# Filler products on TensorE in the gaps of the second layer's serial part

## The chip, the cores and the metric

The kernel runs on the 8 cores of one Trainium2 chip. Each core computes the output of one tile of 128 tokens and exchanges nothing with the others. The metric is the device time of the slowest core, in microseconds (us), lower is better.

## What is computed

Two transformer layers over x (2 sequences of 512 tokens, width 128), both with a cross-attention to a context of 77 rows, 16 heads of width 8, and a mixture of 8 experts with hidden width 512 of which each token takes 2. All is fp32. The reference, cut to the second layer, in which the change lies:

```python
x = _layernorm(x + _attn(x, x, x, ..., True), ln1_g, ln1_b)            # self-attention, causal
x = _layernorm(x + _attn(x, encoder_output, encoder_output, ..., False), ln2_g, ln2_b)  # cross-attention
x = _layernorm(x + _moe(x, router_w, router_b, e_w1, e_b1, e_w2, e_b2), ln3_g, ln3_b)

def _attn(q_in, k_in, v_in, ...):
    Q, Kp, V = (q_in @ wq + bq), (k_in @ wk + bk), (v_in @ wv + bv)     # reshaped to 16 heads of 8
    a = softmax(Q Kp^T / sqrt(HD));  return (a V) @ wo + bo
def _moe(x, ...):
    p = softmax(x @ rw + rb); top 2 of p, softmaxed again, are the weights of 2 experts
    out = sum_e weight_e * (gelu(x @ w1_e + b1_e) @ w2_e + b2_e)
```

## The kernel before

Every core holds its own sequence: four tiles of 128 tokens in the first layer, of which the first is its own. In the second layer only that own tile has queries (`q_tiles` gives 1 for attentions 2 and 3), so the work from the end of the self-attention on is 128 tokens wide and each step needs the one before it.

The whole program is a list of steps in the string `ORDER` (lines 92 to 126), unrolled by `plan()`. Each engine (TensorE, VectorE, ScalarE, GpSimd, SyncE) walks the same list and issues its own part of each step, so the list sets the order on every engine; semaphores make a step wait for what it needs. Steps are named by kind, attention (0, 1 in the first layer, 2 and 3 in the second), half or group. The kinds of the part in question, with the line at which TensorE's part lies:

- `av` (724): probabilities times values into the PSUM tile `ps_o`, two steps per group of heads
- `oev`: ScalarE copies `ps_o` out (535); `otr` (732): its transpose, which VectorE divides by the sums (974, 980)
- `aturn` (548, in the helper `turn_tiles`): transpose of the attention's result, which ScalarE copies to `aT` (498)
- `oproj` (745): the output projection; VectorE adds the residual (987)
- `norma`, `normb`, `normc`: the layer norm, all on VectorE (855 to 879)
- `turn` (548): transpose of the normed tokens, copied by ScalarE (493)
- `qproj` (592): the query projection of 2 times 128 columns, split by ScalarE (474) and VectorE (890) into a high and a low part
- `max` (646): scores of all heads for the row maxima, reduced by VectorE (938); `mcols` (954, 955) and `mt` (655) put them into the queries
- `unit` (694): scores again, exponentials on ScalarE (517)
- `route` (753): the router; `fc1` (798) and `fc2` (809): the two products of an expert, gelu on ScalarE (527)

`PSUM` has three ring banks for the small products, two wide tiles `ps_sc` for `unit` and `fc1`, and `ps_o` for `av`. At its start TensorE computes 20 products of the identity with itself into `ps_o` (line 554, `WARM_UP`), before any input has come. An fp32 product of 128 by 128 shows as two records in the trace, a transpose as one.

```python
            for _ in range(WARM_UP):
                pe.matmul(ps_o[:, 0:128], ident[:, :], ident[:, :], start=True, stop=True)
```

Of the kernel before, what the change touches and what calls it, by code (L numbers as in the profile page):

```python
# [80 lines left out]
def consumer(s):  # L81
# [36 lines left out]
    max 2 0 0 *10; max 2 0 1; mcols 2 0 0; max 2 0 1; mt 2 0 0; kproj 2 1 1; max 2 0 1 *2; unit 2 0 0 *2;  # L118
    max 2 0 1 *6; wload *3; max 2 0 1 *2; mcols 2 0 1; cvproj 1; unit 2 0 0 *2; mt 2 0 1; vproj 2; ckproj 1;
    unit 2 0 1 *2; av 2 0 0; unit 2 0 1; av 2 0 0; oev 2 0 0; unit 2 0 1; av 2 0 1 *2; oev 2 0 1; otr 2 0 0;  # L120
    otr 2 0 1; aturn 2 0; oproj 2 0; norma ln1; normb ln1; normc ln1; resid 3 0; turn ln1; qproj 3 0 0; max 3 0 0 *2;
    mcols 3 0 0; mt 3 0 0; qproj 3 0 1; unit 3 0 0 *2; max 3 0 1 *2; mcols 3 0 1; av 3 0 0; oev 3 0 0; mt 3 0 1;
    unit 3 0 1 *2; av 3 0 1; oev 3 0 1; otr 3 0 0; otr 3 0 1; aturn 3 0; oproj 3 0; norma ln2; normb ln2; normc ln2;
    resid 4 0; turn ln2; route 1 0; rsoft 1 0; fc1 1 0 *2; rgate 1 0; fc1 1 0 *2; fc2 1 0 *2; fc1 1 0 *2; fc2 1 0;
    fc1 1 0; gturn 1 0; fc2 1 0 *2; gbias 1 0; fc1 1 0; fc2 1 0 *3; norma ln3; normb ln3; final
"""

# [34 lines left out]
def build(nc, x_in, ctx_in, watt_in, cols_in, rows_in, mask_in, w_in, b2_in, out):  # L162
# [6 lines left out]
    with ctx:  # L169
        def sb(name, shape, dt=f32):  # L170
            return ctx.enter_context(nc.sbuf_tensor(name, shape, dt))
# [5 lines left out]
        ident = sb("ident", [128, 128])  # L177
# [54 lines left out]
        ps_o = ctx.enter_context(nc.psum_tensor("ps_o", [128, HT * 128], f32))  # L232
# [312 lines left out]
        def _(pe):  # L545
# [9 lines left out]
            for s in PLAN:  # L555
                if s in RING or s in EARLY:
                    bank = bank_of(s)
                    bank_written = signals(s)[0]
                    if s in RING and RING[s] >= BANKS:
                        pe.wait_ge(done[RING[s] % BANKS], RING[s] // BANKS)  # L560
                if s[0] == "turn":
                    n = s[1:]
                    if n[0] == "ctx":
                        pe.wait_ge(xhat_ready, ORD[("normc",) + n] + 1)
# [47 lines left out]
                elif s[0] == "cvproj":  # L612
# [5 lines left out]
                              start=True, stop=True).then_inc(bank_written, 1)  # L618
                elif s[0] == "max":
# [7 lines left out]
                    if is_self(a):  # L627
# [6 lines left out]
                        else:  # L634
# [3 lines left out]
                            if m % (2 * GH) == 0:  # L638
# [4 lines left out]
                                      start=False, stop=True).then_inc(bank_written, 1)  # L643
# [52 lines left out]
                elif s[0] == "av":  # L696
# [17 lines left out]
                    for b, (g, kb) in enumerate(blocks):  # L714
                        for j in range(GH):
# [6 lines left out]
                            else:  # L722
                                vals, pr = vc_aug[a // 2][:, head, :], probs[0:SE, j % 2, b * nq:(b + 1) * nq]
                            ins = pe.matmul(ps_o[R * j:R * (j + 1), 0:nq], vals, pr, start=g == 0 and kb == 0,  # L724
                                            stop=g == 1 and kb == last)
# [13 lines left out]
                elif s[0] == "oproj":  # L739
# [3 lines left out]
                    for t in range(q_tiles(a)):  # L743
                        c = queries(a, h).start + t * 128
                        ins = pe.matmul(bank[:, t * 128:(t + 1) * 128], aT[:, c:c + 128], watt[a][:, W_O:W_O + 128],  # L745
                                        start=True, stop=True)
# [15 lines left out]
                elif s[0] == "gbias":  # L762
# [3 lines left out]
                    for t in range(HT if L == 0 else 1):  # L766
                        c = (h * HT + t) * 128
                        ins = pe.matmul(bank[:, t * 128:(t + 1) * 128], combT[:, c:c + 128], b2[:, L, :],
                                        start=True, stop=True)
# [30 lines left out]
                elif s[0] == "fc2":  # L800
# [5 lines left out]
                    for i in range(HT if L == 0 else 1):  # L806
                        for c in range(NC):
# [3 lines left out]
                                            start=c == 0, stop=c == NC - 1)  # L811
# [4 lines left out]
        def _(dve):  # L816
# [12 lines left out]
            for s in PLAN:  # L829
# [52 lines left out]
                elif s in SPLIT:  # L882
# [5 lines left out]
                    for n, (c, w, bias, _) in enumerate(split_parts(s)):  # L888
                        def rest(dst, r=slice(0, 128)):
                            return dve.scalar_tensor_tensor(dst, bank[r, c:c + w], cols[r, bias:bias + 1],  # L890
                                                            hi_part[i % HI_PARTS][r, c:c + w].bitcast(f32), ALU.add, ALU.subtract)

                        if s[0] == "kproj":
                            a, gp, kh = s[1:]
                            ks = slice(kh * 256, (kh + 1) * 256)
                            ins = rest(k_st[gp][:, n, ks] if a == 0 else k1[:, 2 * gp + n, ks])
                        elif s[0] == "ckproj":
                            ins = rest(kc[s[1]][:, n, :])
                        elif s[1] == 2:
                            for j in range(GH):  # L900
                                rj = slice(R * j, R * (j + 1))
                                ins = rest(q1_m[rj, 2 * s[3] + n, j, :], rj)
                        else:
                            a, h, gp = s[1:]
                            ins = rest(q[a][:, 2 * gp + n, queries(a, h)])
# [262 lines left out]
```

## Time and profile before

| | |
|---|---|
| device time, median of 3 runs | 271.22 us (270.87 to 272.21) |
| span of the profiled execution, slowest core (core 1) | 268.9 us |
| what lies around that span, against the median | 2.3 us |
| spans of the 8 cores | 266.5 to 268.9 us |
| TensorE matmul busy | 220.7 us (82%), 1691 records |
| TensorE weight load busy | 177.0 us (66%) |
| VectorE busy | 170.0 us (63%) |
| ScalarE busy | 130.0 us (48%) |
| GpSimd busy | 44.7 us (17%) |
| mean granted TensorE clock, core 1 | 0.891 |

The page gives no time of its own for the profiled execution beside the span of its cores; the 2.3 us are the median of the runs less that span. Busy shares are means over stages with different limits. The granted clock is a share of 2.4 GHz: 1.00 is 2.4 GHz, 0.50 is 1.2 GHz.

### The profile page before, as it was taken

The numbers are of one execution on the slowest core, as the hardware profiler recorded it, in microseconds if no ns is written. First come the engines' busy times: TensorE is split into PE (matmuls) and PEld (weight loads), VectorE is DVE, ScalarE is ACT, GpSimd is POOL, SyncE is SP. The second block draws the span as 40 slices with busy tenths as digits, with TensorE's granted clock in tenths as the row PEclk, the third lists the DMA queues.
The fourth block names the chain that finished last, engine by engine and source line by source line (L and its number), as shares of the span: only waits on it lengthen the run. The fifth ranks groups of instructions, "written<-read, shape, count | busy, mean of one in ns | idle before, by whom it ended". The sixth has DMA issues, their size and how long they took to land. (4 is left out here: it accounts for less than half of the span.)

```text
span 268.9 us, 4677 instructions; the slowest of 8 cores (266.5 to 268.9 us)
## 1 busy us (share of the span) xinstructions
PE 220.7 (82%) x1691; PEld 177.0 (66%) x1691; DVE 170.0 (63%) x520; ACT 130.0 (48%) x245; POOL 44.7 (17%) x67
## 2 busy tenths in 40 slices
PE   0389697999999998798999999999699925647791
PEld 0389343757766755476899999999678614427791
DVE  7986999899876297585551346564679153345225
ACT  2019400646677846447955676802146711405950
POOL 8920637550000031001000000000000610001000
PEclk9999955799999999979999999999869965555999
DMA  6910785520000002000110233722000000000000
GB/s 162 271 37 0 162 207 165 155 97 0 4 0 2 0 5 98 0 2 0 49 52 4 73 112 89 203 75 78 1 0 2 2 0 0 0 2 2 0 0 10
DMA packets 7390, 14.26 MB, mean 53 GB/s; under 512 B 883, under 2 KB 1736, under 8 KB 7368
## 3 DMA queue, kind: packets, MB, share of 16 engines
q1 hardware_dynamic: 7368, 13.97, 18.4%
q8 instruction: 13, 0.21, 0.4%
q14 instruction: 9, 0.07, 0.1%
HBM read 12.86 MB, written 0.07 MB: 48 GB/s over the span
## 5 line engine op out<-in xcount | busy, mean ns | idle before, releaser
L517 ACT ACTIVATE P<-ps_sc 128x1024 f32<-128x1024 f32 (+2 forms) x46 | 43.6, 986 | 36.5 <-PE ps_sc L694 36.3
L933 DVE TENSOR_REDUCE m_raw<-ps_ring 128x1 f32<-128x512 f32 (+1 forms) x96 | 52.0, 594 | 5.2 <-PE ps_ring L632 2.7
L527 ACT ACTIVATE P<-ps_sc,cols 128x256 f32<-128x256 f32 (+1 forms) x96 | 33.7, 449 | 22.8 <-PE ps_sc L796 19.4
L809 PE MATMUL ps_ring<-w,P 128*128 128x128 f32 x320 | 38.2, 275 | 0.0
L809 PEld LDWEIGHTS ps_ring<-w,P 128*128 128x128 f32 x320 | 36.9, 192 | 0.2
L632 PE MATMUL ps_ring<-k_m,q 128*128 128x512 f32 x64 | 28.9, 547 | 2.1 <-DMA k_m<-k_st 1.6
L1061 DVE SCALAR_TENSOR_TENSOR x<-ps_ring,comb,x 128x128 f32<-128x128 f32 x39 | 12.2, 347 | 28.9 <-PE ps_ring L809 27.4
L474 ACT ACTIVATE hi_part<-ps_ring,cols 128x256 fp32r<-128x256 f32 (+2 forms) x40 | 18.0, 524 | 20.5 <-PE ps_ring L581 10.0
L632 PEld LDWEIGHTS ps_ring<-k_m,q 128*128 128x128 f32 x64 | 13.7, 226 | 12.4 <-DVE m_raw L933 7.4
L724 PE MATMUL ps_o<-P,v_aug 128*32 128x256 f32 (+1 forms) x384 | 21.5, 349 | 0.2 <-ACT P L517 0.2
L694 PE MATMUL ps_sc<-q,k_m 128*128 128x256 f32 x128 | 21.2, 295 | 0.0
L694 PEld LDWEIGHTS ps_sc<-q,k_m 128*128 128x128 f32 x128 | 18.6, 194 | 3.7 <-ACT P L517 1.1
L794 PE MATMUL ps_sc<-mT_hi,w_hi 128*128 128x256 f32 x64 | 19.2, 301 | 0.1
L443 POOL TENSOR_SCALAR kc_m<-kc,cols 128x312 fp32r<-128x312 f32 x8 | 8.4, 1066 | 64.0 <-DVE kc L890 64.0
L796 PE MATMUL ps_sc<-mT_hi,w_lo 128*128 128x256 f32 x64 | 18.1, 283 | 0.0
L795 PE MATMUL ps_sc<-mT_lo,w_hi 128*128 128x256 f32 x64 | 18.0, 282 | 0.0
L554 PE MATMUL ps_o<-ident 128*128 128x128 f32 x40 | 6.8, 351 | 11.4 <-DVE ident_r L828 11.4
L724 PEld LDWEIGHTS ps_o<-P,v_aug 128*32 128x32 f32 x384 | 9.9, 109 | 7.5 <-issue 2.5
L554 PEld LDWEIGHTS ps_o<-ident 128*128 128x128 f32 x40 | 6.6, 264 | 11.4 <-DVE ident_r L828 11.4
L890 DVE SCALAR_TENSOR_TENSOR q<-ps_ring,cols,hi_part 128x256 fp32r<-128x256 f32 (+1 forms) x18 | 7.3, 449 | 10.4 <-ACT hi_part L474 10.0
L641 PE MATMUL ps_ring<-mask_r,ident_r 128*128 128x256 f32 x32 | 11.6, 379 | 2.4 <-DVE k_m L890 2.4
L890 DVE SCALAR_TENSOR_TENSOR k_m<-ps_ring,cols,hi_part 32x128 fp32r<-32x128 f32 (+1 forms) x24 | 9.1, 392 | 6.1 <-ACT hi_part L474 5.2
(149 smaller groups left out, 392.1 us busy)
## 6 DMA issues: line engine op xcount, KB each, us to landing
w<-in_w SPq DMA_DIRECT2D x24, 256.0 KB, 3.6
watt<-in_watt SPq DMA_DIRECT2D x4, 512.0 KB, 5.0
w_raw<-in_w SPq DMA_DIRECT2D x8, 256.0 KB, 3.5
k_m<-k_st SPq DMA_DIRECT2D x8, 128.0 KB, 2.5
rows<-in_rows SPq DMA_DIRECT2D x1, 896.0 KB, 8.7
watt<-in_watt SPq DMA_DIRECT2D x4, 128.0 KB, 4.7
w_raw<-in_mask SPq DMA_DIRECT2D x2, 256.0 KB, 8.7
x<-in_x SPq DMA_DIRECT2D x1, 256.0 KB, 3.1
```

Source lines behind the costliest of these rows:

```text
L474: ins = act.activation(hi_part[i % HI_PARTS][:, c:c + w], bank[:, c:c + w], ACT.Identity, bias=col(bias + low[0]), scale=col(low[1]))
L517: act.activation(P[t % PRING][0:p, :, 0:w], ps_sc[t % 2][0:p, :, 0:w], ACT.Exp, scale=float(HD) ** -0.5, **hidden_keys).then_inc(wide_done, 1)
L527: ins = act.activation(dst, src, ACT.Gelu, bias=col(COL_B1 + (L * E + e) * NC + c))
L632: pe.matmul(bank[:, :], q[a][:, 2 * gp + g, q0 + t * 128:q0 + (t + 1) * 128], k_m[:, 2 * gp + g, j, :], start=True, stop=True).then_inc(ba ...
L694: ins = pe.matmul(sc[0:p, jj, i * nq:(i + 1) * nq], keys, q[a][:, g, qs], start=True, stop=True)
L724: ins = pe.matmul(ps_o[R * j:R * (j + 1), 0:nq], vals, pr, start=g == 0 and kb == 0, stop=g == 1 and kb == last)
L794: pe.matmul(dst, w_hi[e][:, m], mT_hi[:, n], start=True, stop=False)
L795: pe.matmul(dst, w_hi[e][:, m], mT_lo[:, n], start=False, stop=False)
L796: ins = pe.matmul(dst, w_lo[e][:, m], mT_hi[:, n], start=False, stop=True)
L809: ins = pe.matmul(bank[:, i * 128:(i + 1) * 128], hidden(P[t % PRING], L, c)[:, i * 128:(i + 1) * 128], w, start=c == 0, stop=c == NC - 1)
L890: return dve.scalar_tensor_tensor(dst, bank[r, c:c + w], cols[r, bias:bias + 1], hi_part[i % HI_PARTS][r, c:c + w].bitcast(f32), ALU.add, ...
L933: dve.tensor_reduce(m_raw[i % 2][:, t, g, j:j + 1], bank[:, 0:S if a == 0 else S // HALVES], AX.X, ALU.max).then_inc(bank_done, 1)
```

## The change

A new kind of step, `heat n`, stands at ten places of the list, in the part of the second layer from the end of the self-attention to the router. TensorE alone acts on it: it issues n products of the identity with itself into `ps_o`, the same product as in the warm-up, with no wait and no signal; nobody reads them. The ten steps hold 3, 2, 13, 3, 7, 6 and then 3, 2, 13, 3 products, 55 in all, or 110 records. Nothing else moves.

```diff
@@ -118,10 +118,10 @@
     max 2 0 0 *10; max 2 0 1; mcols 2 0 0; max 2 0 1; mt 2 0 0; kproj 2 1 1; max 2 0 1 *2; unit 2 0 0 *2;
     max 2 0 1 *6; wload *3; max 2 0 1 *2; mcols 2 0 1; cvproj 1; unit 2 0 0 *2; mt 2 0 1; vproj 2; ckproj 1;
     unit 2 0 1 *2; av 2 0 0; unit 2 0 1; av 2 0 0; oev 2 0 0; unit 2 0 1; av 2 0 1 *2; oev 2 0 1; otr 2 0 0;
-    otr 2 0 1; aturn 2 0; oproj 2 0; norma ln1; normb ln1; normc ln1; resid 3 0; turn ln1; qproj 3 0 0; max 3 0 0 *2;
-    mcols 3 0 0; mt 3 0 0; qproj 3 0 1; unit 3 0 0 *2; max 3 0 1 *2; mcols 3 0 1; av 3 0 0; oev 3 0 0; mt 3 0 1;
-    unit 3 0 1 *2; av 3 0 1; oev 3 0 1; otr 3 0 0; otr 3 0 1; aturn 3 0; oproj 3 0; norma ln2; normb ln2; normc ln2;
-    resid 4 0; turn ln2; route 1 0; rsoft 1 0; fc1 1 0 *2; rgate 1 0; fc1 1 0 *2; fc2 1 0 *2; fc1 1 0 *2; fc2 1 0;
+    otr 2 0 1; heat 3; aturn 2 0; heat 2; oproj 2 0; heat 13; norma ln1; normb ln1; normc ln1; resid 3 0; turn ln1; heat 3; qproj 3 0 0;
+    heat 7; max 3 0 0 *2; heat 6; mcols 3 0 0; mt 3 0 0; qproj 3 0 1; unit 3 0 0 *2; max 3 0 1 *2; mcols 3 0 1; av 3 0 0; oev 3 0 0; mt 3 0 1;
+    unit 3 0 1 *2; av 3 0 1; oev 3 0 1; otr 3 0 0; otr 3 0 1; heat 3; aturn 3 0; heat 2; oproj 3 0; heat 13; norma ln2;
+    normb ln2; normc ln2; resid 4 0; turn ln2; heat 3; route 1 0; rsoft 1 0; fc1 1 0 *2; rgate 1 0; fc1 1 0 *2; fc2 1 0 *2; fc1 1 0 *2; fc2 1 0;
     fc1 1 0; gturn 1 0; fc2 1 0 *2; gbias 1 0; fc1 1 0; fc2 1 0 *3; norma ln3; normb ln3; final
 """
 
@@ -558,7 +558,11 @@
                     bank_written = signals(s)[0]
                     if s in RING and RING[s] >= BANKS:
                         pe.wait_ge(done[RING[s] % BANKS], RING[s] // BANKS)
-                if s[0] == "turn":
+                if s[0] == "heat":
+
+                    for _ in range(s[1]):
+                        pe.matmul(ps_o[:, 0:128], ident[:, :], ident[:, :], start=True, stop=True)
+                elif s[0] == "turn":
                     n = s[1:]
                     if n[0] == "ctx":
                         pe.wait_ge(xhat_ready, ORD[("normc",) + n] + 1)
```

On TensorE, from the end of the self-attention to the query projection's maxima. Before (the rows are line, operation, tile written and tiles read, shape, repeats):

```order
L732 MATMUL ps_ring<-ident,o_sb 128x128 x2
L548 MATMUL ps_ring<-ident,a_tok 128x128
L745 MATMUL ps_ring<-watt,aT 128x128
L548 MATMUL ps_ring<-ident,xhat 128x128
L592 MATMUL ps_ring<-qcT,watt 128x128 x2
L646 MATMUL ps_ring<-kc_m,q 128x312 x2
L655 MATMUL ps_ring<-ident_r,m_cols 128x128 x2
```

and with the change, from right behind the same two transposes on (lines of the code behind the inserted branch are higher by 4):

```order
L564 MATMUL ps_o<-ident 128x128 x3
L548 MATMUL ps_ring<-ident,a_tok 128x128
L564 MATMUL ps_o<-ident 128x128 x2
L749 MATMUL ps_ring<-watt,aT 128x128
L564 MATMUL ps_o<-ident 128x128 x13
L548 MATMUL ps_ring<-ident,xhat 128x128
L564 MATMUL ps_o<-ident 128x128 x3
L596 MATMUL ps_ring<-qcT,watt 128x128 x2
L564 MATMUL ps_o<-ident 128x128 x7
L650 MATMUL ps_ring<-kc_m,q 128x312 x2
L564 MATMUL ps_o<-ident 128x128 x6
L659 MATMUL ps_ring<-ident_r,m_cols 128x128 x2
```

Six steps of fillers (L564) stand between the same real products, `otr`, `aturn`, `oproj`, `turn`, `qproj`, `max` and `mt`; behind that the order is as before until the cross-attention's end.

On TensorE, from the last transposes of the cross-attention (L732) to the first expert. Before:

```order
L732 MATMUL ps_ring<-ident,o_sb 128x128 x2
L548 MATMUL ps_ring<-ident,a_tok 128x128
L745 MATMUL ps_ring<-watt,aT 128x128
L548 MATMUL ps_ring<-ident,xhat 128x128
L753 MATMUL ps_ring<-cols,mT 128x8
L798 MATMUL ps_sc<-mT,w_1_0 128x128 x4
```

and with the change:

```order
L736 MATMUL ps_ring<-ident,o_sb 128x128 x2
L564 MATMUL ps_o<-ident 128x128 x3
L548 MATMUL ps_ring<-ident,a_tok 128x128
L564 MATMUL ps_o<-ident 128x128 x2
L749 MATMUL ps_ring<-watt,aT 128x128
L564 MATMUL ps_o<-ident 128x128 x13
L548 MATMUL ps_ring<-ident,xhat 128x128
L564 MATMUL ps_o<-ident 128x128 x3
L757 MATMUL ps_ring<-cols,mT 128x8
L802 MATMUL ps_sc<-mT,w_1_0 128x128 x4
```

Four steps of fillers stand here, the last ahead of the router's product (L757); between L659 above and L736 here nothing is added.

## Rows read from the trace of the kernel before

**Rows 1.** The page, 40 equal slices of the span: PE busy, TensorE clock in tenths.
```profile
PE   0389697999999998798999999999699925647791
...
PEclk9999955799999999979999999999869965555999
```

**Rows 2.** Core 1, stretches: us, its length, PE busy (records), granted clock, DMA share, GB/s.
```profile
213.60:217.30 3.70, 2.25 (x37) 0.99 0.00 0
216.00:218.00 2.00, 0.84 (x3) 0.81 0.00 0
218.00:220.00 2.00, 0.00 (x0) 0.50 0.00 0
246.00:248.00 2.00, 2.00 (x11) 0.51 0.02 4
248.00:250.00 2.00, 1.65 (x14) 1.00 0.00 0
```

**Rows 3.** Core 7, one stretch, same columns.
```profile
219.00:245.00 26.00, 14.87 (x83) 0.50 0.00 1
```

**Rows 4.** Timeline, PE, 213 to 244 us: start, length, line, tiles, records, idle before.
```profile
213.65 1.08 PE L724 MATMUL ps_o<-P,v_aug 128*32 128x128 f32 x32 [0.20 <-ACT P L517]
...
216.23 0.30 PE L548 MATMUL ps_ring<-ident,a_tok 128*128 128x128 f32 x1 [0.71 <-DVE a_tok L980]
216.99 0.54 PE L745 MATMUL ps_ring<-watt,aT 128*128 128x128 f32 x2 [0.46 <-ACT aT L498]
220.81 0.45 PE L548 MATMUL ps_ring<-ident,xhat 128*128 128x128 f32 x1 [3.29 <-DVE xhat L879]
221.90 1.20 PE L592 MATMUL ps_ring<-qcT,watt 128*128 128x128 f32 x4 [0.64 <-ACT qcT L493]
224.77 0.60 PE L646 MATMUL ps_ring<-kc_m,q 128*128 128x312 f32 x1 [1.67 <-issue]
226.89 0.47 PE L655 MATMUL ps_ring<-ident_r,m_cols 128*128 128x128 f32 x2 [1.26 <-DVE m_cols L955]
227.15 1.18 PE L592 MATMUL ps_ring<-qcT,watt 128*128 128x128 f32 x4
...
235.17 1.08 PE L724 MATMUL ps_o<-P,vc_aug 77*32 77x128 f32 x16 [0.77 <-ACT P L517]
236.18 0.99 PE L732 MATMUL ps_ring<-ident,o_sb 128*128 128x128 f32 x2
237.89 0.45 PE L548 MATMUL ps_ring<-ident,a_tok 128*128 128x128 f32 x1 [0.71 <-DVE a_tok L980]
238.79 0.77 PE L745 MATMUL ps_ring<-watt,aT 128*128 128x128 f32 x2 [0.46 <-ACT aT L498]
242.85 0.45 PE L548 MATMUL ps_ring<-ident,xhat 128*128 128x128 f32 x1 [3.29 <-DVE xhat L879]
243.94 0.56 PE L753 MATMUL ps_ring<-cols,mT 128*128 128x8 f32 x2 [0.64 <-ACT mT L493]
```

**Rows 5.** Timeline, PE, the same shapes at the high clock elsewhere.
```profile
112.72 0.38 PE L646 MATMUL ps_ring<-kc_m,q 128*128 128x312 f32 x1 [0.18 <-issue]
...
205.28 0.34 PE L655 MATMUL ps_ring<-ident_r,m_cols 128*128 128x128 f32 x2
...
249.43 1.13 PE L798 MATMUL ps_sc<-mT,w 128*128 128x128 f32 x8 [0.35 <-ACT P L527]
```

**Rows 6.** Stretches, line 554 alone (the warm-up products), before and after 15.84 us.
```profile
11.40:15.84 4.44, 4.42 (x20) 1.00 0.59 167
15.84:18.05 2.21, 2.21 (x22) 1.00 0.00 0
```

**Rows 7.** Timeline, ACT, second layer's first experts.
```profile
248.14 1.14 ACT L527 ACTIVATE P<-ps_sc,cols 128x128 f32<-128x128 f32 x4 [0.34 <-PE ps_sc L798]
249.30 1.28 ACT L541 ACT_TABLE_LOAD   x1
```

**Rows 8.** Core 1, the stretch that gets no fillers: columns as in rows 2.
```profile
227.20:236.10 8.90, 6.72 (x58) 0.50 0.00 0
```


## Prediction

> **What bounds the kernel now.** I read the slices of the page first. TensorE (PE) is busy in eight or nine tenths of most slices up to the 32nd (about 215 us) and in two to six tenths of the four behind it, and its granted clock reads 5 just there [rows 1]. The reader is to see that this is the one long stretch in which the clock is low while PE has little to do.
>
> Then the stretches of core 1. Over 216 to 218 us the mean clock is 0.81, which for two levels of 1.00 and 0.50 puts the fall at 217.24 us; from 218 us it is 0.50; over 246 to 248 us it is 0.51, over 248 to 250 us 1.00, so it rose at about 247.96 us. Ahead of the fall PE was busy for 2.25 us of 3.70 [rows 2]. Some 31 us run at 1.2 GHz. The other cores do the same; core 7 stands for them [rows 3].
>
> Then PE's timeline in that stretch. It is a chain: every PE group has idle time before it, put down to VectorE or ScalarE, and those in turn wait for the group before [rows 4]. No engine is full here, so each nanosecond of a PE product counts, and so does each by which a filler is still running when its successor becomes ready. VectorE's layer norm (3.29 us of PE idle, twice) does not depend on TensorE's clock.
>
> **What the low clock costs.** The same shapes have rows at both levels. A transpose takes 0.45 us low (at 220.81) and 0.30 high (at 216.23) [rows 4]. `qproj`'s four records take 1.20 us low. At high, eight such records take 1.13 [rows 5]; with a pace of 0.11 us per record (below) four take 1.13 - 4 x 0.11 = 0.69. The first `max` product takes 0.60 low and 0.38 high, `mt` 0.47 and 0.34 [rows 4, 5]. `av` takes 1.08 us for 32 records at high and 1.08 for 16 at low [rows 4], so 16 cost 0.54 more when low.
>
> **What a filler costs.** Twenty products like it open the program, 40 records. The first 20 records took 4.44 us, the other 20 (22 in the row, as two reach over from before) 2.21 [rows 6]. The clock column says 1.00 for both, but the same record at half the pace is the other level, so the pace decides: 0.222 us per record low, 0.111 high, and the rise came 4.4 us after back-to-back identity products began. That also shows that products of the identity do raise the clock. A step of n fillers (2n records) takes at high 0.67 us for 3, 0.44 for 2, 2.89 for 13, 1.55 for 7, 1.33 for 6; at low twice that.
>
> **The room for it.** The next record can start one pace behind the one before, while a record's length holds the drain too (0.30 against 0.11 high, 0.45 against 0.22 low). So the room is the idle time before the next group plus about 0.2 us: 0.91, 0.66, 3.49, 0.84, 1.87 and 1.46 us for the six steps of the first set, from idle times of 0.71, 0.46, 3.29, 0.64, 1.67 and 1.26 [rows 4]. At high each fits (0.67, 0.44, 2.89, 0.67, 1.55, 1.33), so a filler costs nothing as long as the clock stays up; the cover is VectorE's and ScalarE's work between the products, and without it the 34 fillers would cost their 7.5 us. No semaphore is touched, no DMA is issued, and nothing else queues behind them but PE's own next product. `ps_o` has been copied out before the fillers write it (`otr` waits for that copy).
>
> **First set, clock held.** PE runs almost without a pause from the `av` steps to `mt 3 0 0`, and the clock was high at their start, so I take it to stay high. Saved: `oproj` about 0.1 (half of its 0.54 us is at high already), `turn` 0.15, `qproj` 1.20 - 0.69 = 0.51, first `max` 0.22 (the second is hidden behind VectorE's reduction), `mt` 0.13, the second `qproj` 1.18 - 0.69 = 0.49, and the next `max`, of the same shape, 0.22. Sum 1.8 us.
>
> **Then nine microseconds without fillers.** From the second `qproj` to the end of the last `av` PE was busy 6.72 us of 8.90 at low [rows 8]. At high this work is roughly half, some 3.4 us in about 7.5, thinner than the 2.25 of 3.70 us ahead of the old fall. So I expect the clock to fall in here, some 2 to 6 us behind the last filler, near `max 3 0 1` or the `unit` and `av` behind it. What is left there is worth between 0 (falls at once) and 1.1 us (never falls: `mt` 0.13, `av` 0.54, the transpose behind it 0.15, and an estimate of 0.3 for `unit`). The nearer end is 0; I take 0.2.
>
> **Second set, entered at low.** Three fillers take 1.33 us in a room of 0.91 + 0.03: `aturn` is 0.39 late. Two take 0.89 in 0.69: `oproj` 0.20 late. But PE is now dense from 236.18 us on, and the warm-up took 4.4 us of that to raise the clock, so it rises early in the 13 fillers. From 236.18 us to the end of `oproj`, 0.59 late, are 3.8 us; PE still pauses in them, so I take 1.3 us low rather than 0.7. With those (6 records) and 20 records at 0.111 they take 3.5 us in 3.49. Bounds: 0 late if it rises before them, 0.9 if 3 us are low (13.5 records plus 12.5 at 0.111 are 4.4 us). I take 0.1 late. From there all is high: `turn` saves 0.15, three fillers (0.67) fit into 0.84, `route` saves between 0 and 0.28, I take 0.1. In the experts ScalarE no longer waits 0.34 us for the second `fc1` [rows 7], since eight records take 1.13 us and not 1.7, less than one gelu group (1.14). Behind that the table load at 249.30 follows ScalarE alone, and the clock is high in both kernels. Set two: -0.39 - 0.20 - 0.1 + 0.15 + 0.1 + 0.34 = -0.1 us.
>
> **Sum.** 1.8 + 0.2 - 0.1 = 1.9 us. The profiled execution spans 268.9 us and becomes 267.0; with the 2.3 us around it that is 271.2, the median of the runs, to **269.3 us** (-0.7%). A difference within 0.5% (1.36 us) counts as none.
>
> **A rule that says more.** What stood before the fall: PE's idle gaps were 0.20 to 0.71 us, and the clock fell while `oproj` of 216.99 us ran, ahead of the 3.29 us pause [rows 2, 4]. The Trainium skill ("TensorE: Matmul & The Clock Gate", section "Why this matters for your kernels") advises against PE-idle gaps of microseconds between bursts, and ties the fall to an idle stretch. By that rule the clock would not fall between the two sets, where no gap is that long, and the sum would be that of the first rival. The trace disagrees with it at 217.24 us.
>
> **Rivals.**
> 1. *The clock stays high throughout.* Then the middle gives 1.1 instead of 0.2, `aturn` 0.15 and `oproj` 0.3 more, and the lateness of 0.69 is gone: 1.9 + 0.9 + 0.45 + 0.7 = 4.0 us, 267.2. For it: no long gap. Against it: the thin middle [rows 8] and the old fall [rows 2]. Chance 0.10.
> 2. *The fall comes right behind the last filler and the rise late.* The first set gives 1.4, the second is 0.9 late in the 13 fillers: about 0.8 us saved, 270.4. Since the slowest of eight cores counts and the moment differs by core, this is likelier than its mirror image. Chance 0.17.
> 3. *The second set never leaves the low clock.* The 13 fillers take 5.8 us in 3.5 (2.3 late), the last three 1.33 in 0.87 (0.46 late), with 0.39 and 0.20 before; nothing is regained in `turn`, `route` and `fc1`. That is 3.35 late against 2.0 gained: 1.3 us slower, 272.5. It decides if the clock is still low when the 13 end; each microsecond low inside them costs half a microsecond. Against it: the warm-up's rise after 4.4 us. Chance 0.08, half of it beyond 0.5%.
> 4. *Fillers neither hold nor raise the clock.* Then the first set is late too: 2.3 + 0.46 + (3.1 - 1.9) + (2.7 - 1.5) = 5.2, with the second 8.5 us slower, 279.7. Against it stand the identity products of the warm-up [rows 6]. Chance 0.04.
>
> My forecast has 0.61, with a range of its own of 268.6 to 270.0. Faster: 0.10 and most of 0.61, 0.67. Within 0.5%: the edge of the forecast, rival 2 and half of rival 3, 0.25. Slower: 0.08. The range runs from rival 1 to just past rival 2, 267.2 to 271.0, and leaves out rivals 3 and 4.
>
> **What would show it.** In the changed kernel's profile: clock 1.00 over 216 to about 227 us; `qproj` at about 0.7 us and not 1.2; `mt 3 0 0` about 1 us earlier against the last `av` of the self-attention; a fall between that and the end of the cross-attention; `aturn` and `oproj` of attention 3 with "L564" ahead of them and not VectorE or ScalarE; a rise within the 13 fillers; no ScalarE wait before the second gelu group. Wrong would be a clock that falls inside the first set, one that stays high through the middle, or `turn ln2` more than 0.3 us behind the layer norm's end.

## The result and the profile after

| | before | with the change |
|---|---|---|
| device time, median of 15 runs each | 270.87 us (269.94 to 272.37) | 268.99 us (267.46 to 270.21) |
| ratio | | 0.9922, 95% interval 0.9899 to 0.9945 |
| span, slowest core | 268.9 us (core 1) | 267.6 us (core 2) |
| TensorE matmul busy, records | 220.7 us, 1691 | 229.4 us, 1801 |
| mean granted TensorE clock of that core | 0.891 | 0.934 |

The change is faster by 0.78%. By the ratio that is 2.1 us, by the medians 1.9 us, where 1.9 us (269.3) were forecast. Here and below, executions in a slower state of the chip are left out, as that of 290.59 us of the kernel with 20 products for 13, in which four cores show a mean clock of 0.79 to 0.85.

The slices of the page, as [rows 1]: TensorE (PE) busy and its granted clock.

```profile
PE   0289698999999997798999999999689999597891
...
PEclk9999955699999999979799999999979999869999
```

The clock of the four slices from the 33rd on reads 9, 9, 8 and 6 where it read 6, 5, 5 and 5. PE is busy for 9, 9, 5 and 9 tenths of them, where it was 2, 5, 6 and 4. The stretches of core 2 (length, PE busy with the records, granted clock, DMA share, GB/s), as [rows 2]:

```profile
216.00:230.00 14.00, 12.30 (x97) 1.00 0.00 0
230.00:232.00 2.00, 0.97 (x19) 1.00 0.04 8
232.00:234.00 2.00, 1.30 (x8) 0.57 0.00 0
236.00:238.00 2.00, 2.00 (x10) 0.50 0.00 0
238.00:240.00 2.00, 2.00 (x15) 0.72 0.00 0
240.00:242.00 2.00, 2.00 (x19) 1.00 0.00 0
```

The clock is 1.00 up to 232.3 us (the mean of 0.57 over 232 to 234 us puts the fall there), low for 6.8 us, and back at 239.1 us (0.72 over 238 to 240 us): 7 low microseconds in place of 31. PE's timeline on that core, as [rows 4] (L564 are the fillers; the real products' lines are higher by 4 except L548):

```profile
214.74 1.08 PE L728 MATMUL ps_o<-P,v_aug 128*32 128x128 f32 x32 [0.19 <-ACT P L517]
...
218.38 3.07 PE L564 MATMUL ps_o<-ident 128*128 128x128 f32 x26
221.83 0.30 PE L548 MATMUL ps_ring<-ident,xhat 128*128 128x128 f32 x1 [0.38 <-DVE xhat L883]
221.97 0.83 PE L564 MATMUL ps_o<-ident 128*128 128x128 f32 x6
222.77 0.68 PE L596 MATMUL ps_ring<-qcT,watt 128*128 128x128 f32 x4
...
225.49 1.50 PE L564 MATMUL ps_o<-ident 128*128 128x128 f32 x12
227.03 0.34 PE L659 MATMUL ps_ring<-ident_r,m_cols 128*128 128x128 f32 x2
227.21 0.68 PE L596 MATMUL ps_ring<-qcT,watt 128*128 128x128 f32 x4
...
229.54 0.53 PE L650 MATMUL ps_ring<-kc_m,q 128*128 128x312 f32 x2 [0.88 <-issue]
...
231.45 0.34 PE L659 MATMUL ps_ring<-ident_r,m_cols 128*128 128x128 f32 x2 [0.81 <-DVE m_cols L959]
...
234.37 1.08 PE L728 MATMUL ps_o<-P,vc_aug 77*32 77x128 f32 x16 [0.77 <-ACT P L517]
235.38 0.99 PE L736 MATMUL ps_ring<-ident,o_sb 128*128 128x128 f32 x2
236.17 1.49 PE L564 MATMUL ps_o<-ident 128*128 128x128 f32 x6
237.45 0.42 PE L548 MATMUL ps_ring<-ident,a_tok 128*128 128x128 f32 x1
237.66 1.06 PE L564 MATMUL ps_o<-ident 128*128 128x128 f32 x4
238.52 0.63 PE L749 MATMUL ps_ring<-watt,aT 128*128 128x128 f32 x2
238.94 3.15 PE L564 MATMUL ps_o<-ident 128*128 128x128 f32 x26
242.44 0.30 PE L548 MATMUL ps_ring<-ident,xhat 128*128 128x128 f32 x1 [0.34 <-DVE xhat L883]
...
243.39 0.36 PE L757 MATMUL ps_ring<-cols,mT 128*128 128x8 f32 x2
```

All times below are counted from the start of the self-attention's last `av`, 214.74 us here and 213.65 us before. In the first set the fillers cost nothing: the 13 end before the norm does (0.38 us idle at 221.83), the transpose takes 0.30 us, `qproj` 0.68 (was 1.20). At the second set's start, at the low clock, the 3 fillers take 1.49 us and `aturn` follows without a pause, so it waited for them; so did `oproj`. Then 26 records take 3.15 us, and 0.34 us of idle time is left. ScalarE (start, length, line):

```profile
245.91 2.17 ACT L527 ACTIVATE P<-ps_sc,cols 128x128 f32<-128x128 f32 x8
248.09 1.28 ACT L541 ACT_TABLE_LOAD   x1
```

The eight gelus of the first two experts now run as one piece of 2.17 us, without the wait of 0.34 us of [rows 7].

### The profile page after: what moved, and what is told of

The parts are those of the page before. It is cut to its first block and busy times, and to the rows that moved or that the text cites. A ratio compares the mean times of both kernels' runs of the same rounds, so it can differ in the third digit from the quotient of the medians.

```text
span 267.6 us, 4897 instructions; the slowest of 8 cores (260.5 to 267.6 us)
## 1 busy us (share of the span) xinstructions
PE 229.4 (86%) x1801; PEld 187.6 (70%) x1801; DVE 169.5 (63%) x520; ACT 129.8 (49%) x245; POOL 44.7 (17%) x67
## 5 line engine op out<-in xcount | busy, mean ns | idle before, releaser
L728 PE MATMUL ps_o<-P,v_aug 128*32 128x256 f32 (+1 forms) x384 | 21.5, 349 | 0.2 <-ACT P L517 0.2
L698 PE MATMUL ps_sc<-q,k_m 128*128 128x256 f32 x128 | 21.5, 299 | 0.0
L798 PE MATMUL ps_sc<-mT_hi,w_hi 128*128 128x256 f32 x64 | 19.8, 310 | 0.0
L799 PE MATMUL ps_sc<-mT_lo,w_hi 128*128 128x256 f32 x64 | 18.7, 293 | 0.0
L800 PE MATMUL ps_sc<-mT_hi,w_lo 128*128 128x256 f32 x64 | 18.7, 292 | 0.0
L554 PE MATMUL ps_o<-ident 128*128 128x128 f32 x40 | 7.5, 376 | 11.4 <-DVE ident_r L832 11.4
L554 PEld LDWEIGHTS ps_o<-ident 128*128 128x128 f32 x40 | 7.3, 288 | 11.4 <-DVE ident_r L832 11.4
L564 PE MATMUL ps_o<-ident 128*128 128x128 f32 x110 | 15.1, 289 | 0.0
L564 PEld LDWEIGHTS ps_o<-ident 128*128 128x128 f32 x110 | 14.5, 208 | 0.0
```

What stands on the lines that cost most here:

```text
L698: ins = pe.matmul(sc[0:p, jj, i * nq:(i + 1) * nq], keys, q[a][:, g, qs], start=True, stop=True)
L798: pe.matmul(dst, w_hi[e][:, m], mT_hi[:, n], start=True, stop=False)
L799: pe.matmul(dst, w_hi[e][:, m], mT_lo[:, n], start=False, stop=False)
L800: ins = pe.matmul(dst, w_lo[e][:, m], mT_hi[:, n], start=False, stop=True)
```

## The experiments

To see a stretch apart from the rest, I took two lengths on every core of a profile: from the core's first PE record to the start of the last `av` of the self-attention (no kernel changes anything there, but for one named below), and from that start to the core's last instruction, the tail. Medians of eight cores, in us:

| kernel | tail | least to most | slowest core's span against before | ratio of the timed runs to before |
|---|---|---|---|---|
| before | 55.2 | 54.8 to 55.2 | | |
| the change | 52.9 | 52.1 to 53.5 | not on record | 0.9922 (0.9899 to 0.9945) |
| first set only | 53.3 | 52.9 to 53.5 | -1.9 | 0.9903 (0.9868 to 0.9938) |
| second set only | 54.9, again 54.8 | 54.7 to 55.1 | -0.4, again -0.4 | 0.9962 (0.9944 to 0.9981), again 0.9973 (0.9949 to 0.9996) |
| middle filled too | 51.3, again 51.3 | 51.3 to 51.3 | -4.2, again -3.9 | 0.9815 (0.9787 to 0.9843), again 0.9851 (0.9812 to 0.9890) |
| the same and one more gap | 51.3 | 51.3 to 51.4 | -4.0 | 0.9839 (0.9814 to 0.9864) |
| one column per filler | 60.1 | 59.9 to 61.8 | +6.5 | 1.0208 (1.0176 to 1.0240) |
| 20 for 13 | 53.7 | 53.6 to 54.4 | | one execution, 269.88 us |
| 3 for 13 | 53.5 | 52.1 to 54.9 | | one execution, 268.13 us |
| second set without its first two steps | 52.9 | 52.7 to 53.8 | | one execution, 269.65 us |

The fourth column is the span of the slowest core, in the mean over the executions, less the same of the kernel before. Its 95% intervals are 0.4 to 0.8 us to either side.

The part ahead of the tail lies between 198.4 and 203.3 us in these profiles, from core to core and execution to execution, more than most of these edits move. So the tails carry the mechanisms, and the timed ratios only say whether the whole follows.

The timed gains are larger than those of the tails, and the executions show where the rest lies. In the 74 executions of kernels with fillers, the time is 1.76 to 1.94 us above the span of the slowest core. In 45 executions of the kernel before it is 1.77 to 2.94 us above it, 2.1 to 2.4 us in the mean of each batch. So 0.3 to 0.6 us of each timed gain lies outside the cores' spans. No run shows why. The spans themselves moved as the tails did, within their intervals; only the one-column kernel's moved more, and there the slowest cores have a tail of 61.6 to 61.8 us.

**The first set alone.** The four steps of the second set are taken out:

```diff
-    ... otr 3 0 1; heat 3; aturn 3 0; heat 2; oproj 3 0; heat 13; norma ln2; normb ln2; normc ln2; resid 4 0; turn ln2; heat 3; route 1 0;
+    ... otr 3 0 1; aturn 3 0; oproj 3 0; norma ln2; normb ln2; normc ln2; resid 4 0; turn ln2; route 1 0;
```

> Only the first six steps of fillers (3, 2, 13, 3, 7, 6). Theory (the gain is TensorE products running at the high clock): the chain from the last av of the self-attention to mt 3 0 1 is 1.9 us shorter, as in the changed kernel, and what follows is as before, at the low clock to the first experts: 1.4 to 2.1 us faster than before, ratio about 0.993. Rival (the gain comes from the second set, since the experts begin at the high clock): less than 0.5 us faster.

Measured: `mt 3 0 1` stands 16.70 us behind the last `av` (median of the cores), as in the changed kernel, and 18.39 before. The tail is 1.9 us shorter, and so is the slowest core's span. The theory holds, the rival does not. The timed ratio is lower than the expected 0.993, which its interval holds, and it is no worse than the changed kernel's: the second set cannot be seen in the timed runs, only in the tail.

**The second set alone.** The first six steps are taken out and the last four stay.

> Only the last four steps (3, 2, 13, 3). Theory: they are entered at the low clock, aturn and oproj are 0.4 and 0.2 us late, turn, route and the second gelu group win back 0.15, 0.1 and 0.34: between 0.3 us slower and 0.5 us faster than before, ratio 0.999 to 1.001. Rival (each set is worth about half): 1 us faster, ratio 0.996.

> The kernel with the last four steps only, once more. The stretch that it changes was 0.34 us shorter in the profile, the timed runs 1.0 us. Theory (the excess is how the clock happened to fall in the 200 us ahead of the stretch, which the change does not touch): ratio nearer to 0.9987 than to 0.9962, 0.3 to 0.6 us. Rival (the second set saves something outside the stretch): 0.996 again.

Measured: `aturn` is late (2.07 us behind the start of the two `otr`, before 1.71), and the tail is 0.34 us shorter, the second time 0.43, inside the expected range. The timed ratios are not: 0.9962 is the rival's 0.996 and below the expected 0.999 to 1.001, and 0.9973 the second time is no nearer to 0.9987 than to 0.9962, though its interval holds both. The chance of the part ahead, which the theory named, does not seem to make the difference. The slowest core's span is shorter by 0.4 us both times, as the tail is, and the other 0.6 and 0.3 us lie outside the spans, as told above. So inside the kernel the second set alone is worth 0.3 to 0.4 us.

**The middle filled too.** Three more steps, which wait for `ps_o` to have been read where they must:

```diff
-    ... mt 3 0 0; qproj 3 0 1; unit 3 0 0 *2; max 3 0 1 *2; mcols 3 0 1; av 3 0 0; oev 3 0 0; mt 3 0 1;
-    unit 3 0 1 *2; av 3 0 1; ...
+    ... mt 3 0 0; qproj 3 0 1; unit 3 0 0 *2; warm 4; max 3 0 1 *2; mcols 3 0 1; av 3 0 0; oev 3 0 0; mt 3 0 1; warm 2;
+    unit 3 0 1 *2; warm 5; av 3 0 1; ...
...
-                if s[0] == "heat":
+                if s[0] in ("heat", "warm"):
+                    if s[0] == "warm" and s[1] != 4:
+                        pe.wait_ge(o_ready, ORD["oev", 3, 0, 0] + 1)
```

> All ten steps, and three more between them: 4 products behind the two units of group 0, 2 behind mt 3 0 1, 5 behind the two units of group 1. Theory: the clock stays at 1.00 from the self-attention to the end, the late aturn and oproj are gone, and mt, unit, av and the transposes run at high: 3.4 to 4.0 us faster than before, ratio about 0.987. Rival (the middle is set by ScalarE's exponentials and VectorE, so its clock is worth nothing, and more fillers only add delay): as the changed kernel, 2.1 us or less, ratio 0.992.

> The kernel with fillers in the middle too, once more. Its stretch was 3.9 us shorter, the timed runs 4.8 us. Theory (chance ahead of the stretch): ratio 0.9856, 3.9 us, within the noise. Rival (keeping the clock up saves something outside the stretch): 0.9815 again.

The stretches of core 7 and rows of its PE timeline (L565 are the fillers):

```profile
216.00:230.00 14.00, 12.63 (x114) 1.00 0.00 1
230.00:244.00 14.00, 11.77 (x107) 1.00 0.01 2
```

```profile
226.57 1.10 PE L565 MATMUL ps_o<-ident 128*128 128x128 f32 x8
...
229.69 0.68 PE L565 MATMUL ps_o<-ident 128*128 128x128 f32 x4
230.38 0.77 PE L699 MATMUL ps_sc<-q,kc_m 128*77 128x128 f32 x8
230.98 1.33 PE L565 MATMUL ps_o<-ident 128*128 128x128 f32 x10
232.24 0.65 PE L729 MATMUL ps_o<-P,vc_aug 77*32 77x128 f32 x16
...
233.51 0.83 PE L565 MATMUL ps_o<-ident 128*128 128x128 f32 x6
234.39 0.30 PE L548 MATMUL ps_ring<-ident,a_tok 128*128 128x128 f32 x1
...
238.89 0.30 PE L548 MATMUL ps_ring<-ident,xhat 128*128 128x128 f32 x1 [0.38 <-DVE xhat L884]
```

`av` takes 0.65 us and not 1.08, `aturn` starts 1.57 us behind the first `otr` and not 2.07, and all eight cores have the same tail of 51.3 us, 3.9 below before. The expected 3.4 to 4.0 us are met by the tail, and the rival falls: holding the clock through the middle is worth 1.6 us over the changed kernel, the second set's late steps with it. The timed ratio, 0.9815, is lower than the expected 0.987. Repeated it is 0.9851, and that interval holds both 0.9856 and 0.9815; the spans give 4.2 and 3.9 us. The kernel takes 266.06 and 266.59 us, and only the last one below, with one more gap filled, is as fast.

**One column per filler.** The same 55 products, cut to one column:

```diff
-                        pe.matmul(ps_o[:, 0:128], ident[:, :], ident[:, :], start=True, stop=True)
+                        pe.matmul(ps_o[:, 0:1], ident[:, :], ident[:, 0:1], start=True, stop=True)
```

> The same ten steps and the same 55 products, but each streams one column of the identity and not 128: the same number of instructions in the same places, the same breaks in TensorE's idle time, next to no streaming. Theory (the clock follows how much TensorE streams): the clock falls where it fell before and rises where it rose, no gain, ratio 1.000 with at most 0.1 % lateness. Rival (it is enough that TensorE's idle time is broken): the clock stays high in the first set and the time is as that of the changed kernel, 0.992.

Stretches and PE timeline of core 1:

```profile
217.30:222.30 5.00, 5.00 (x28) 0.52 0.00 0
224.90:227.60 2.70, 2.70 (x15) 0.50 0.00 0
```

```profile
217.28 5.32 PE L564 MATMUL ps_o<-ident 128*128 128x1 f32 x26
222.46 0.45 PE L548 MATMUL ps_ring<-ident,xhat 128*128 128x128 f32 x1
...
224.84 2.98 PE L564 MATMUL ps_o<-ident 128*128 128x1 f32 x14
```

The clock fell at 217.5 us, where it fell before, and on this core came back at 255.1 us. On all eight cores it fell while these records ran (3.7 to 6.3 us behind the last `av`), with no PE pause above 0.23 us in the 6 us ahead of it. The first row reads PE busy for all of its 5.00 us and the second for all of 2.70, at 0.50; the weight loads are busy for all of both as well. So neither breaks in the idle time nor back-to-back records and weight loads held the clock here, and the edit changed nothing but the columns of each product.

I had not expected the price; the expectation allowed 0.1% and the time grew by 2.1%. A record of one column takes as long as one of 128 (26 in 5.32 us, 0.21 each once the clock is low), and each loads 128 by 128 weights. That made this kernel the slower case of the rivals. On core 1 `turn` starts 5.5 us behind `oproj`, not 3.7. On five cores the clock fell only in the later part of the first 13, and the lateness of four of them begins with the steps behind the norm. The tail grew by 4.9 us: 2.35 up to `mt 3 0 0`, 1.9 by the 13 of the second set, the rest by its smaller steps. On the three cores whose clock fell early it grew by 6.4 to 6.7 us.

**20 for 13.** The step behind `oproj 2 0` holds 20 products.

> The changed kernel with 20 products behind oproj 2 0 and not 13. Theory (at the high clock a filler is free up to the room of 3.49 us and costs its 0.222 us beyond): 20 take 4.44 us, so turn ln1 starts 0.9 to 1.0 us later against oproj 2 0 than in the changed kernel (3.75 us there, 4.7 here) and every later step by as much. Rival (TensorE lets a ready product overtake, or the clock's gain absorbs it): 3.75 us as before.

Core 0, PE timeline:

```profile
217.73 0.46 PE L749 MATMUL ps_ring<-watt,aT 128*128 128x128 f32 x2
218.03 4.63 PE L564 MATMUL ps_o<-ident 128*128 128x128 f32 x40
222.49 0.27 PE L548 MATMUL ps_ring<-ident,xhat 128*128 128x128 f32 x1
```

`turn` starts 4.76 us behind `oproj` and not 3.74, and waits for nothing but the fillers. `mt 3 0 0` is 1.0 us late (13.28 us behind the last `av`, not 12.29). Seven too many are 14 records, at 0.111 us each 1.55 us, of which the room took 0.5. The theory holds.

**3 for 13.** The same step holds 3.

> The changed kernel with 3 products behind oproj 2 0 and not 13, so that TensorE idles some 2.8 us there. Theory (the clock follows how busy TensorE was in the stretch, and cores meet it at different moments): on some cores the clock falls during or behind the layer norm and is back within the fillers that follow; there turn, qproj and the seven fillers run low and mt 3 0 0 comes up to 2 us late against the changed kernel; on others it holds and nothing is lost. Rival (the 13 are decoration, the smaller steps hold the clock): no core falls ahead of mt 3 0 0, tail as in the changed kernel.

Core 3, one of those on which the clock fell, PE timeline:

```profile
214.02 0.83 PE L564 MATMUL ps_o<-ident 128*128 128x128 f32 x6
217.47 0.45 PE L548 MATMUL ps_ring<-ident,xhat 128*128 128x128 f32 x1 [2.62 <-DVE xhat L883]
...
218.99 1.06 PE L596 MATMUL ps_ring<-qcT,watt 128*128 128x128 f32 x4
219.85 3.19 PE L564 MATMUL ps_o<-ident 128*128 128x128 f32 x14
...
224.82 0.34 PE L659 MATMUL ps_ring<-ident_r,m_cols 128*128 128x128 f32 x2
```

On six of eight cores the clock fell during the norm or just behind it, for 3.4 or 6.8 us, and `mt 3 0 0` stands 13.2 to 14.4 us behind the last `av`. On core 3, the worst, `qproj` takes 1.06 us and the 14 filler records 3.19. On the other two cores `mt 3 0 0` stands at 12.29 us, as in the changed kernel. PE's longest idle time there is 2.6 us. So 3 products are too few, and what they cost a core is a matter of when it meets them. The median tail is 0.6 us longer; the one execution, 268.13 us, shows no loss.

**The second set without its first two steps.** `heat 3` and `heat 2` ahead of `aturn 3 0` and `oproj 3 0` are taken out.

> The changed kernel without the 3 and 2 products ahead of aturn 3 0 and oproj 3 0. Theory (these two steps run low, are 0.4 and 0.2 us late, but start the rise): aturn and oproj come 0.56 us earlier against the last otr, the rise comes one step of the clock later, more of the 13 run low, and turn ln2 stands 1 us or more later against oproj 3 0 than in the changed kernel (3.9 us): on most cores the tail is longer by 0.3 to 1.3 us. Rival (they only cost their lateness): the tail is 0.5 us shorter.

Core 1:

```profile
234.65 0.99 PE L736 MATMUL ps_ring<-ident,o_sb 128*128 128x128 f32 x2
236.36 0.45 PE L548 MATMUL ps_ring<-ident,a_tok 128*128 128x128 f32 x1 [0.72 <-DVE a_tok L984]
237.27 0.77 PE L749 MATMUL ps_ring<-watt,aT 128*128 128x128 f32 x2 [0.46 <-ACT aT L498]
237.83 4.98 PE L564 MATMUL ps_o<-ident 128*128 128x128 f32 x26
242.65 0.27 PE L548 MATMUL ps_ring<-ident,xhat 128*128 128x128 f32 x1
```

`aturn` and `oproj` are on time, but the 26 records now take 4.98 us on this core and `turn` starts 5.4 us behind `oproj`, not 3.9. Over the cores it is 4.6 to 5.4 us, so the expected 1 us or more was reached on two of the eight and 0.7 to 1.0 on the others. The median of the tail is the same as with the two steps: neither the theory's "on most cores longer" nor the rival's 0.5 us shorter.

The cores can be compared by where the clock fell. Where it fell 17.5 us behind the last `av`, the tail is 53.8 us without (two cores) and 52.9 with the two steps (five cores). At 19.5 us it is 52.9 without and 52.1 with them, and at 16.3 us 53.35 and 53.5, one core each. So the two steps cost their 0.56 us and give back up to 1.5 us, in two of the three cases more than they cost; with so few cores the sizes are estimates.

**Another gap, elsewhere.** On top of the middle, 8 products in a gap of 2.07 us ahead of the second layer's self-attention maxima:

```diff
-    ... kproj 2 0 1;
+    ... kproj 2 0 1; heat 8;
```

> The kernel with fillers in the middle too, and 8 more products behind kproj 2 0 1, where TensorE waits 2.07 us for VectorE before the maxima of the second layer's self-attention (idle at 189 to 192 us in the profile before). Theory: no core's clock falls at 185 to 194 us any more; but VectorE's reductions set the pace of these maxima (about 0.4 us each against two records of 0.21 low), so little is gained: 0 to 0.5 us against the kernel with the middle filled, ratio to before 0.980 to 0.987. Rival (a fall costs the same wherever it is): 1 us more, 0.978.

Measured: 265.83 us, ratio 0.9839 (0.9814 to 0.9864) against a before of its own, against 0.9815 and 0.9851 without it, so no gain can be told in the timed runs. No core's clock fell in the 25 us ahead of the tail any more, and the tail is 51.3 us as without.

The expectation took VectorE's reductions to set the pace of these maxima, so that the low clock costs little there. The cores of the kernel without the 8 products show otherwise. In its second profile the clock fell there on seven cores, for 3.4 us, and not on core 6. VectorE's reductions on core 3 and on core 6:

```profile
190.66 4.66 DVE L938 TENSOR_REDUCE m_raw<-ps_ring 128x1 f32<-128x256 f32 x11
189.66 3.87 DVE L938 TENSOR_REDUCE m_raw<-ps_ring 128x1 f32<-128x256 f32 x11
```

The same eleven take 0.79 us longer where the clock fell. In all profiles but this experiment's, the first product behind the gap stands 20.6 us ahead of the last `av` on the 37 cores whose clock stayed up, 21.2 to 21.5 us on the 49 on which it fell for 3.4 us, and 21.9 and 22.0 us on the two on which it fell for 6.8. So a fall there costs a core 0.7 to 0.9 us, or 1.3 to 1.5, and the 8 products save that on each core that would have fallen. Which cores fall differs from execution to execution (one of eight in the first profile without them, seven in the second), and the slowest core need not be one of them. Six executions are too few to see the gain in the time.

## Why the prediction was right, and where it was off

- **The first set, 1.8 us.** From the last `av`, `mt 3 0 0` stands at 12.29 us where it stood at 13.24 [rows 4]: 0.95 us, forecast 0.98 (`oproj`, `turn`, `qproj`, `max`). The second group's `max` stands at 14.80, was 16.35: 1.55. `mt 3 0 1` at 16.71, was 18.47: 1.76. All fillers fitted. The terms were right to 0.06 us.
- **The old fall.** The prediction took core 1 for all: a fall at 217.24 us, 3.6 us behind the last `av` and ahead of the norm. Core 2 is like it. On the six others the clock fell 5.8 to 6.2 us behind the last `av`, some 2 us into PE's pause of 3.29 us. The sum was little changed by that: `mt 3 0 0` stands at 13.16 us on most of those cores, so they gained 0.88 us where core 1 gained 0.95.
- **The fall in the middle.** It came at 232.3 us on core 2, 5.3 us behind the last filler, and on all cores between 16.3 and 19.5 us behind the last `av`, which is 4.0 to 7.3 us behind the last filler; 2 to 6 were forecast. The middle gave 0.13 us more (`av` at 19.63, was 21.52: 1.89 in all) where I took 0.2. That the clock could be held there, and what that would bring (rival 1, 4.0 us), the kernel with the middle filled showed as 3.9.
- **The second set, -0.1 us, was mis-sized.** It gave +0.45 on this core. Its first two steps came as computed: `aturn` at 22.71, was 24.24, so 0.36 of the lead of 1.89 was lost (forecast 0.39), and `oproj` lost 0.17 more (forecast 0.20). The step that missed is the time at the low clock inside the 13 fillers, taken as 1.3 us: the clock rose at 239.1 us, 0.2 us behind their start, and they ended with 0.34 us to spare, where I had 0.1 late. `oproj` itself took 0.63 us and not 0.77, so `turn` stands 1.50 us early where `oproj` stood 1.36. `turn` saved 0.15 as forecast. `route` took 0.36 us and not 0.56 (forecast a gain of 0.1). The table load at 249.30 [rows 7] stands at 33.35 us, was 35.65: 2.30 in all. Its gelu term was 0.34 and measured 0.45, as the second group needs no wait at all. The second set alone gave 0.34 and 0.43 us in its tail.
- **The rivals.** The prediction's rule on idle gaps, from the Trainium skill ("TensorE: Matmul & The Clock Gate", section "Why this matters for your kernels"), spoke for a clock that stays up between the sets. The trace disagrees: it fell on all eight cores with no PE pause above 1.0 us in the 6 us ahead of it. The kernel with one column per filler disagrees as well. Rival 2 (early fall, late rise) is in part what core 7 did: fall at 16.3 us, rise at 26.5, `turn` 4.4 us behind `oproj`, tail 53.5. But its first set gave all of its 1.7 us, since even this fall came 4 us behind the last filler, and it still gained 1.3 us. The rival's own terms (1.4 for the first set, 0.9 lost in the second) give 0.5 us and 270.7, not 0.8 and 270.4. What rival 4 would cost the one-column kernel showed in part: 4.9 us in the tail where I had 8.5. Of the difference, 2.3 is the first 13, which most cores passed while the clock was still high, and 0.5 the steps behind them. The second 13 cost 1.9 where I had 2.3, and its smaller steps 0.6 where I had 1.05.
- **The whole, and what was luck.** The tail is 2.3 us shorter, the timed runs 1.9 or 2.1, the forecast was 1.9. The slowest core's span was forecast as 267.0 us and is 267.1 in the mean of 15 executions. The time around it was taken as 2.3 us and is 1.8, which is why the runs read 268.99 and not 269.3. The second set came out 0.55 us better than its term, and the slowest core spent 203.3 us ahead of the tail in its profile, 1.1 more than before, so that its span is only 1.3 us shorter. These cancel in part: that the time came out so near is partly luck, that the chain became some 2 us shorter by the steps named is not.

## What to carry to other kernels

Where TensorE's products lie on the critical path with idle time between them, look at the granted clock of that stretch first. At the low level each product in it is up to twice as long. Products that nobody reads, put behind the last real one, held the clock here, and they cost nothing as long as they end before the next real one is ready. Size them by the pace at the level they will run at. Leave no thin stretch in the chain: the middle without fillers let the clock fall on all cores, and with them it stayed up. Do not shorten the filler's moving side: with one column it took the same time and did not hold the clock. Before you put a low clock down as harmless because another engine seems to set the pace, compare cores on which it fell with cores on which it did not; here such a fall cost 0.8 us.

## What was not expected

A record with one column took 0.21 us at the low and 0.11 at the high clock, the same as one with 128. The weight-load rows are busy without a pause beside them, so the weight load seems to set the pace of such fp32 records, and it follows the granted clock too. And with TensorE's records back to back for 5.00 of 5.00 us the clock stayed at 0.50 [the one-column kernel's stretches]: the busy share of the profile does not say what the clock will do.

The time around the cores' spans is shorter with any fillers, 1.8 us against 2.1 to 2.4; the cause stays open.
